# A gap of 64 bytes behind each head's part in the HBM scratch rows of a four-stage attention kernel

## The edit

Each (channel, head) part of the four scratch tensors gets 32 further bfloat16 elements, which are never written or read. The loads name rows as (row, head, position) instead of merging head and position, which the gap no longer allows. The order of all instructions stays.

```diff
+GAP = 32
-        q0d = nc.dram_tensor("q0d", (3, D0, NH0, T), BF16, kind="Internal").ap()
-        k0d = nc.dram_tensor("k0d", (3, D0, NH0, 2 * T), BF16, kind="Internal").ap()
-        q1d = nc.dram_tensor("q1d", (3, D1, NH1, T), BF16, kind="Internal").ap()
-        k1d = nc.dram_tensor("k1d", (5, D1, KV1, T), BF16, kind="Internal").ap()
+        q0d = nc.dram_tensor("q0d", (3, D0, NH0, T + GAP), BF16, kind="Internal").ap()[:, :, :, 0:T]
+        k0d = nc.dram_tensor("k0d", (3, D0, NH0, 2 * T + GAP), BF16, kind="Internal").ap()[:, :, :, 0:2 * T]
+        q1d = nc.dram_tensor("q1d", (3, D1, NH1, T + GAP), BF16, kind="Internal").ap()[:, :, :, 0:T]
+        k1d = nc.dram_tensor("k1d", (5, D1, KV1, T + GAP), BF16, kind="Internal").ap()[:, :, :, 0:T]
@@ rows
-                return d[first:first + n].rearrange("p c h q -> (p c) (h q)")
+                return d[first:first + n].rearrange("p c h q -> (p c) h q")
@@ a_gather, and in the same way k0s here, k1s and q1s in b_stack
-                    sp.dma_start(q0s[D0 * to:D0 * (to + n)].rearrange("r h q -> r (h q)"), rows(q0d, of, n)).then_inc(s_q0_stack, 16)
+                    sp.dma_start(q0s[D0 * to:D0 * (to + n)], rows(q0d, of, n)).then_inc(s_q0_stack, 16)
```

More of the change, by code:

```diff
@@ L342, in a_gather @@
                 for of, to, n in ((0, 3, 3), (0, 1, 2), (0, 0, 1)):
-                    sp.dma_start(q0s[D0 * to:D0 * (to + n)].rearrange("r h q -> r (h q)"), rows(q0d, of, n)).then_inc(s_q0_stack, 16)
+                    sp.dma_start(q0s[D0 * to:D0 * (to + n)], rows(q0d, of, n)).then_inc(s_q0_stack, 16)
                 sp.wait_ge(s_k0_gather, 16 * (u + 1))
                 for of, to, n in ((0, 3, 3), (1, 1, 2), (2, 0, 1)):
-                    sp.dma_start(k0s[D0 * to:D0 * (to + n)].rearrange("r h q -> r (h q)"), rows(k0d, of, n)).then_inc(s_k0_stack, 16)
+                    sp.dma_start(k0s[D0 * to:D0 * (to + n)], rows(k0d, of, n)).then_inc(s_k0_stack, 16)
             def a_maxima(u):
@@ L367, in b_stack @@
                 for to in range(3):
-                    sp.dma_start(k1s[3 * D1 * to:3 * D1 * (to + 1)].rearrange("r k q -> r (k q)"), rows(k1d, to, 3)).then_inc(s_k1_stack, 16)
+                    sp.dma_start(k1s[3 * D1 * to:3 * D1 * (to + 1)], rows(k1d, to, 3)).then_inc(s_k1_stack, 16)
                 sp.wait_ge(s_q1_gather, 16 * (u + 1))
                 for to in range(3):
-                    sp.dma_start(q1s[3 * D1 * to:3 * D1 * (to + 1)].rearrange("r h q -> r (h q)"), rows(q1d, 0, 3)).then_inc(s_q1_stack, 16)
+                    sp.dma_start(q1s[3 * D1 * to:3 * D1 * (to + 1)], rows(q1d, 0, 3)).then_inc(s_q1_stack, 16)
             def c_maxima(u):
```

## The program it belongs to

```python
# block 0: 16 heads of 16 channels; queries from x (128), keys from ctx and x (256)
q  = (x @ q_w + q_b).reshape(b, 128, 16, 16)
kv = (concat([ctx, x], 1) @ kv_w + kv_b).reshape(b, 256, 16, 16, 2)
attn = einsum('bkhd,bnhd->bhkn', q, kv[..., 0]) / 16
attn = softmax(where(mask, attn, -inf))
x = mlp(rmsnorm(einsum('bhkn,bnhd->bkhd', attn, kv[..., 1]) @ out_w + out_b + x)) + x
# block 1: 32 query heads on 8 key heads, 8 channels each
q, k, v = x @ Wq + bq, ctx @ Wk + bk, ctx @ Wv + bv
scores = einsum('bkgld,bksd->bkgls', q, k) / sqrt(8) + mask
x = layernorm(einsum('bkgls,bksd->bkgld', softmax(scores), v) @ Wo + bo + x)
# block 2: attention over 128 channels as positions; block 3: attention on two fused weights
```

## Baseline

| | |
|---|---|
| time, median of 3 runs (lowest to highest) | 820.36 us (820.02 to 824.13) |
| profiled execution: time, span | 815.04 us, 813.2 us |
| busy: TensorE, VectorE, ScalarE, GpSimd | 652.7, 467.4, 341.5, 135.5 us |
| DMA | 66.67 MB in 46158 packets, 2430 of them of 8 KB or more |
| chain that ended last | PE 54%, issue 15%, DVE 11%, DMA 10%, ACT 7% |

### One profiled run, no edit

How to read it: one execution, slowest core, us unless ns; L and a number is a source line. 1 busy time by engine, 2 the same in 40 slices (tenths; PEclk the granted TensorE clock), 3 DMA queues, 4 the chain that set the end, 5 groups by cost and what they waited for, 6 DMA issues and landing times.

```text
span 813.2 us, 12761 instructions
## 1 busy us (share of the span) xinstructions
PE 652.7 (80%) x4592; PEld 454.3 (56%) x4592; DVE 467.4 (57%) x1922; ACT 341.5 (42%) x701; POOL 135.5 (17%) x109
## 2 busy tenths in 40 slices
PE   3277856898989798997899798979897987976685
PEld 2235643665577566764687466745674666654243
DVE  3050216545966577656766587658764876456552
ACT  2104500555255625553346326652655253641242
POOL 4300303030401121121203040304021210020000
PEclk9757978699989989998889899989999899995587
DMA  9801175008420824072503641183209220130100
GB/s 283 207 13 42 41 149 117 25 27 178 102 53 2 197 67 107 2 178 52 141 2 94 124 115 41 37 181 91 65 7 210 64 53 1 42 97 17 42 0 14
DMA packets 46158, 66.67 MB, mean 82 GB/s; under 512 B 3976, under 2 KB 37776, under 8 KB 43728
## 3 DMA queue, kind: packets, MB, share of 16 engines
q1 hardware_dynamic: 46096, 65.86, 33.2%
HBM read 49.14 MB, written 15.99 MB: 80 GB/s over the span
## 4 chain that ended last, share of the span: by engine, by line
PE 54%; issue 15%; DVE 11%; DMA 10%; ACT 7%; SPq 2%; POOL 2%; POOLq 0%; DVEq 0%; ACTq 0%
PE bank_b L396 10%; PE bank_a L396 9%; PE bank_b L521 7%; DMA q1s<-q1d 6%; DVE m L921 5%; PE bank_a L473 4%; PE bank_c L555 4%; ACT p L753 3%; PE bank_c L584 3%; PE bank_a L463 3%; PE bank_c L572 2%; PE bank_a L444 2%; DVE p L1009 2%; PE bank_d L669 2%; DMA q1d<-q1p 1%
## 5 line engine op out<-in xcount | busy, mean ns | idle before, releaser
L985 DVE CUSTOM_DVE_ANT_0 masked<-bank_c,m_l 128x128 f32<-128x128 f32 x512 | 113.3, 286 | 21.4 <-issue 21.1
L921 DVE TENSOR_REDUCE m<-bank_a 128x2 f32<-128x512 f32 x128 | 81.8, 681 | 66.6 <-PE bank_a L444 65.6
L1009 DVE TENSOR_TENSOR p<-bank_c,m_s 128x512 f32<-128x512 f32 x128 | 82.0, 686 | 57.7 <-PE bank_c L572 56.7
L803 ACT ACTIVATE p<-p 128x512 f32<-128x512 f32 x128 | 77.2, 628 | 57.3 <-DVE p L1009 56.0
L444 PE MATMUL bank_a<-k0s,q0s 97*128 97x256 bf16 x256 | 53.6, 319 | 52.1 <-issue 43.4
L753 ACT ACTIVATE p<-bank_a 128x512 f32<-128x512 f32 x128 | 70.0, 595 | 24.7 <-PE bank_a L463 23.4
L444 PEld LDWEIGHTS bank_a<-k0s,q0s 97*128 97x128 bf16 x256 | 21.6, 107 | 79.7 <-issue 47.0
L521 PE MATMUL bank_b<-w_down,p 128*128 128x256 f32 x256 | 60.8, 382 | 3.4 <-ACT p L783 3.4
L463 PE MATMUL bank_a<-q0s,k0s 100*128 100x128 bf16 x512 | 50.7, 237 | 14.1 <-ACT p L753 10.4
L396 PE MATMUL bank_b<-n_t,w_up 128*128 128x256 f32 x256 | 59.8, 388 | 1.7 <-ACT p L783 1.0
L555 PE MATMUL bank_c<-k1s,q1s 72*128 72x128 bf16 x512 | 46.4, 237 | 18.4 <-DMA q1s<-q1d 15.2
(11 more groups left out here) (165 smaller groups left out, 1113.4 us busy)
## 6 DMA issues: line engine op xcount, KB each, us to landing
q1s<-q1d SPq DMA_DIRECT2D x24, 384.0 KB
k0d<-k0p SPq DMA_DIRECT2D x8, 768.0 KB, 4.4
k0s<-k0d SPq DMA_DIRECT2D x8, 768.0 KB, 7.3
k0s<-k0d SPq DMA_DIRECT2D x8, 512.0 KB, 10.0
q0d<-q0p SPq DMA_DIRECT2D x8, 384.0 KB, 2.8
q0s<-q0d SPq DMA_DIRECT2D x8, 384.0 KB, 5.3
q1d<-q1p SPq DMA_DIRECT2D x8, 384.0 KB, 3.0
k1s<-k1d SPq DMA_DIRECT2D x24, 96.0 KB
```

What stands on the lines that cost most here:

```text
L803: act.activation(rows, rows, ACT.Exp).then_inc(s_exp1, 1)
L921: dve.tensor_reduce(m0[:, j, 2 * n:2 * n + 2], tile("a", u, k)[:, :].rearrange("p (h n) -> p h n", h=2), AX_X, ALU.max, negate=True).then_ ...
L985: ins = dve.tensor_tensor_reduce(masked[:, k % 2, g, :], tile("c", u, k)[:, g * P:(g + 1) * P], m_l[:, j, :], 1.0, LOWEST, ALU.add, ALU.ma ...
L1009: dve.tensor_tensor(p1[:, kv * G1:(kv + 1) * G1, :], tile("c", u, k)[:, :].rearrange("p (g s) -> p g s", g=G1), m_s[:, j:j + 1, :].broadca ...
```

## Timing with the edit

Run time went up by 4.8%.

The changed kernel takes 861.12 us (860.39 to 862.14), the kernel before 822.21 us in the same comparison: a ratio of 1.0475, 95% interval 1.0438 to 1.0512. It is slower by 39 us where 24 us less were forecast. The profiled execution took 860.96 us, its span is 859.2 us. That of the kernel before, with 815.04 us, was 7 us faster than its median, so the 46.0 us between the two spans are more than the 39 us between the medians.

The account below looks back on a forecast made before the run. Two TensorE waits, for q1s and as k0s lands, were taken to bound the kernel where the change acts; 12 + 8 + 4 = 24 us off 820.36 us gave 796 us, range 776 to 815.

Parts of the forecast that it names:

- 12 us at the wait for q1s: TensorE's score matmuls waiting for q1s, 15.2 us in six rounds: 2 us a round off, about 12 us in all.
- 8 us at that for k0s: TensorE's wait ending as the k0s loads land: 1.2 us a round off, 8 us in seven rounds.
- 4 us of clock: Matmuls behind the waits: shorter idle stretches spare some low-clock matmuls, an estimated 4 us.
- Packets of that size cost no visible rate.: 512-byte packets: loads just behind q1s run at 260 GB/s with 0.89 of engines busy, so small packets lose no rate.
- the forecast 6.5 us: q1s load: 1152 KB at 260 GB/s take 4.4 us, with some 2 us latency 6.5 us instead of 9.05 us.
- What can change is how rows share out over the 16 DMA engines.: Stack loads: q1s has 24 rows, one and a half per engine, busy share falling to 0.66, then 0.35; k0s shares evenly.
- The prediction's case for a slower kernel: Small packets cost full k0s and q0s transfers 10% of rate, 1.7 us in each of eight rounds: 830 us; slower 0.08.

## Looking back

### Why the prediction was wrong

The main cause of the 4.75% is that the stack loads of small packets land later, in front of a TensorE that is already waiting for them. In the traces q1s lands 14.2 us behind the first k1s issue instead of 11.7 us, as a mean of the eight rounds. Of these 2.5 us, 1.0 us is the later start of the q1s issue behind a longer k1s issue, 0.4 us the later landing of the first q1s load, its own longer issue included, and 1.1 us the slower transfer of the other two. TensorE's wait for q1s grew by 20.1 us, which is eight times 2.5 us, its wait for k0s by 4.5 us, and its busy time for the same matmuls by 23.9 us, at a mean granted clock of 0.846 instead of 0.887. (The two profiled executions lie 46.0 us apart, the medians 39 us.)

The prediction named the right place, the waits of TensorE for q1s and for k0s, and the right kind of secondary effect, the low clock behind idle stretches. It added up three gains, 12 us at the wait for q1s, 8 us at that for k0s and 4 us of clock. All three came out as losses, of 20.1, 4.5 and 23.9 us. These steps failed.

**"Packets of that size cost no visible rate."** This was read from loads of 512-byte packets that fill 128 partitions and run at 260 GB/s; in the changed kernel they still run at 265 GB/s. The stack loads of the same packet size, with 24 rows of 32 packets each, ran at 137 to 141 GB/s, where 260 GB/s had been put into the sum; even in packets of 16 KB they had moved only 161 GB/s from their start to their tail. Instead of the forecast 6.5 us, q1s took 10.01 us from its last issue to its landing, longer than the 9.05 us of before. Another transfer's rate was carried over to a load of another shape because the packet size was equal.

**"What can change is how rows share out over the 16 DMA engines."** The forecast took 24 rows as one and a half for each of 16 engines and hoped that smaller packets would spread them more evenly. The share of busy engines no longer fell while q1s moved (0.91 and 0.94 instead of 0.66 and 0.35), but the loads did not spread to more engines. In the packet records of both kernels the three q1s loads of the round that was followed end with 36 packets of four bytes, twelve for each load, and the page counts 3976 packets under 512 bytes in both. The Trainium skill, page DMA: Bandwidth & Descriptors, section Why a DMA increments its semaphore by 16 and not by 1, says that a load uses the largest number of engines up to 16 that divides its slowest dimension, each of them posting its own completion; for 24 rows that is twelve, and the packet records agree. Finer packets within a row leave that dimension as it is.

**The issue was left out of the sum.** SyncE issues one k1s load in 0.80 us instead of 0.36 us, a q1s load in 0.76 us instead of 0.36 us (medians), and the q1s loads stand behind three k1s loads. With the gap in k1d alone, q1s itself unchanged, the kernel took 839.48 us, 1.026 of before: the three k1s loads took 2.52 us to issue instead of 1.14 us. Of these 1.4 us some 1.0 us reach q1s in a round, because in the kernel before SyncE waits there for a gather anyway. With the gap in q1d alone, which leaves k1s as it was and makes the packets of q1s small, the kernel took 843.65 us, 1.030 of before. In both pieces together it took 851.27 us, 1.035; the rest, about 1.2%, is by difference the part of q0s and k0s.

**The clock.** The prediction expected 4 us back from shorter idle stretches; they became longer, and the same effect turned against the kernel. In one round, 10.9 us behind the wait held 124 matmuls at a granted clock of 0.53 instead of 165 at 1.00. Ten additional matmuls ahead of each of the two waits brought the changed kernel from 861.12 to 837.48 us, though they are 73.5 us of work; in the kernel before the same matmuls gave nothing (823.03 us, 1.006). So the low clock is on the path of the changed kernel. How much of the 39 us goes through it stays open: the matmuls of the kernel itself got faster in both cases (632.9 instead of 676.6 us, 623.0 instead of 652.7 us), and in the kernel before the additional ones overran the waits, which are mostly about 1 us there.

That the pieces start off a 256-byte boundary at a pitch of 576 bytes is not the cause: with a gap of 256 bytes the kernel took 864.82 us and q1s ran at 140 to 143 GB/s. The Trainium skill, page DMA: Bandwidth & Descriptors, section How a descriptor splits into AXI transactions, says that the first transaction of a piece off that boundary starts at the boundary below it and fetches bytes that are not used; in these loads it made no difference that could be measured.

The prediction's case for a slower kernel had the small packets slow q0s and k0s, 1.7 us a round, and 830 us. They were slower by less: without the longest, the wait for k0s grew from 28.9 us to 47.9 - 13.8 = 34.1 us in seven rounds, 0.7 us a round. The larger loss lay at q1s, which was counted as the gain.

Open is why the loads of 24 rows run at some 140 GB/s with small packets when 512-byte packets on 128 partitions run at 265 GB/s in the same trace, and why the issue takes twice as long. Twelve engines instead of sixteen would make some 200 GB/s of the 265, an estimate, so the number of engines is not all of it. A load in packets of 2 KB with the same three dimensions, which would part the size of a packet from the shape of the load, was not tried.

### What to carry to other kernels

Take a rate from a load of the same shape (rows, engines, pieces in a row): here two loads of equal packet size ran at 140 and 265 GB/s. Price the issue of each load in the queue as well as its transfer, and look at what the issuing engine waited for there before, which can hide part of a longer issue. Where an engine waits for a load in every round, a microsecond more of waiting can cost about two, because its work behind the wait then runs at the low clock: here 24.6 us of longer waits went with 23.9 us of longer matmuls. Look at the granted clock behind the wait before the wait is made longer. Two changes in the same wait need not add up.

### What the runs showed of the hardware

The time that SyncE takes to issue a load about doubled when its access pattern named three dimensions instead of two, and did not grow with the number of its packets. Issues of the changed kernel, and then of the one with the gap in k1d alone (duration ns min/median/max):

```profile
L370 SPq DMA_DIRECT2D k1s<-k1d x24: 757/804/867, 135.6 to 769.9; - x24
L373 SPq DMA_DIRECT2D q1s<-q1d x24: 757/758/1120, 138.1 to 772.3; - x24
```

```profile
L370 SPq DMA_DIRECT2D k1s<-k1d x24: 758/808/886, 132.7 to 748.8; - x24
L373 SPq DMA_DIRECT2D q1s<-q1d x24: 348/365/542, 135.3 to 750.6; - x24
```

A k1s load of 24 x 8 = 192 packets takes 0.80 us to issue, a q1s load of 24 x 32 = 768 packets 0.76 us, and the same q1s bytes as 24 whole rows 0.36 us. The shape is not all of it: with the gap in q1d alone, behind k1s loads of whole rows, the same 768 packets took 0.88 us.
